# A decoder's first feed-forward as 39 gathered tiles instead of nine dense passes

## What was changed

FFN0 takes the form of FFN1. The shared part stays dense; the 4,096 pairs go in 39 tiles of up to 128 slots. The lists are made by step functions: from counts and prefix sums (`placea` to `placed`) follows where in an expert's order each tile's slots lie, and for every chunk of three tiles VectorE makes step functions of the slot number, which TensorE multiplies with the prefix counts; counting entries gives the token of each slot. The gates are gathered with the tokens, ScalarE scales each tile's result by them, and an indirect DMA adds the rows into one of three DRAM planes, which are cleared at the start; the addition of tile i waits for that of tile i - 3. Before SELF1 the three planes are loaded and added to `x`. GpSimd prepares the halves of the first layer's experts during SELF0 and CROSS0, as it does for the second layer's during SELF1.

```diff
-NW, NG, NY, NR, NX = 3, 16, 8, 4, 4
+NW, NG, NY, NR, NX = 3, 14, 8, 4, 4
+CHUNK = 3
+CHUNKS = TILES // CHUNK
+NSUM = 3
+ROW0 = D + E
...
-        put("logits", FFN1, h=1)
-        put("soft", FFN1)
-        put("top2")
-        put("rank", h=1)
-        put("inverse", h=1)
-        for x in shared[:2 * FT]:
-            put(*x)
-        shared = shared[2 * FT:]
-        side = [(("gT", FFN1, 0), 1)]
+        put("logits", ph, h=1)
+        put("soft", ph)
+        side = [(("gT", ph, 0), 1)]
         for tb in range(B):
-            side += [(("bias", FFN1, tb), 1)] + ([(("gT", FFN1, tb + 1), 1)] if tb + 1 < B else [])
+            side += [(("bias", ph, tb), 1)] + ([(("gT", ph, tb + 1), 1)] if tb + 1 < B else [])
+        lists = []
+        if ph == FFN0:
+            side += cross1_context()
+            for k in BITS:
+                put("bit", k)
+                put("bsum", k, h=1)
+                put("passed", k)
+                for x in shared[:1]:
+                    put(*x)
+                shared = shared[1:]
+            put("choose", h=1)
+            for x in ("a", "b", "c", "d"):
+                put("place" + x, h=1)
+            lists = [("list", c) for c in range(CHUNKS)]
+            for x in lists[:AHEAD // CHUNK]:
+                put(*x, h=1)
+            lists = lists[AHEAD // CHUNK:]
+        else:
+            put("top2")
+            put("rank", h=1)
+            put("inverse", h=1)
+            for x in shared[:2 * FT]:
+                put(*x)
+            shared = shared[2 * FT:]
         extra = [(x, 0) for x in shared]
-        put("gathered", 0, h=1)
+        put("gathered", ph, 0, h=1)
         for i in range(TILES + LAG):
             if i % 2 == 0 and i + 2 < TILES:
-                put("gathered", i // 2 + 1, h=1)
+                put("gathered", ph, i // 2 + 1, h=1)
+            if i % CHUNK == 1 and lists:
+                put(*lists[0], h=1)
+                lists = lists[1:]
             if i < TILES:
-                put("rup", i)
+                put("rup", ph, i)
             if i >= LAG:
-                put("rdown", i - LAG)
-            if i % 4 == 3 and side:
+                put("rdown", ph, i - LAG)
+            if (i % 4 == 3 if ph == FFN1 else i % 2) and side:
                 put(*side[0][0], h=side[0][1])
                 side = side[1:]
             elif i > LAG and extra:
...
-    left = ffn(FFN0, cross0_tail, self_head(SELF1) + self1_lead)
-    run(merge(self1, left, 4))
+    ffn(FFN0, cross0_tail)
+    put("sum", 0)
+    run(norm(SELF1, 0))
+    later = [x for b in range(1, B) for x in [(("sum", b), 0)] + norm(SELF1, b)]
+    run(merge(self_head(SELF1) + self1_lead, later, 2))
+    run(self1)
     run(merge(cross1_steps, self1_tail, 4))
-    ffn_sparse(cross1_tail)
+    ffn(FFN1, cross1_tail)
+    for b in range(B):
+        put("final", b)
...
+        tokens0 = nc.dram_tensor("tokens0", (NT * P, ROW0), F32).ap()
         tokens1 = nc.dram_tensor("tokens1", (NT * P, D), F32).ap()
-        halves = nc.dram_tensor("halves", (E, 2, P, 2, F), F16).ap()
+        halves = nc.dram_tensor("halves", (2, E, 2, P, 2, F), F16).ap()
+        sums = [nc.dram_tensor(f"sums{k}", (NT * P + P, D), F32).ap() for k in range(NSUM)]
...
-            load_expert(0)
+            for k in range(NSUM):
+                zero_row = a["zq"][0, 0:2 * D].bitcast(F32).partition_broadcast(NT * P + P)
+                sp.dma_start(sums[k], zero_row).then_inc(sem("sums_cleared"), 16)
...
+                if key == ("sum", 0):
+                    for i in range(TILES - NY, TILES):
+                        row_stored(sp, FFN0, i)
+                    for b in range(B):
+                        load_back0(b)
...
+            PREPARE_AT = {("mT", SELF0, 6): (0, 1), ("mT", SELF0, 10): (2, 3), ("mT", SELF0, 13): (4,), ("mT", CROSS0, 2): (5,),
+                          ("mT", CROSS0, 6): (6,), ("mT", CROSS0, 10): (7,), ("mT", CROSS0, 13): (8,),
+                          ("mT", SELF1, 1): (9,), ("mT", SELF1, 2): (10, 11), ("mT", SELF1, 6): (12,),
+                          ("mT", SELF1, 10): (13, 14), ("mT", SELF1, 12): (15,), ("mT", SELF1, 14): (16, 17)}
...
+            def prepare(n):
+                ly, e = divmod(n, E + 1)
+                to = 1 - ly if e else ly
+                if n:
+                    pool.wait_ge(sem("halves_low"), 2 * n)
+                if e != 1 and n:
+                    pool.wait_ge(sem("halves_stored"), 16 * 4 * (ly * E + max(e - 1, 0)))
+                if ly and not e:
+                    pool.wait_ge(sem("mx_filled"), routed_down(FFN0, TILES - 1))
                 if not e:
                     for half in (0, 32):
-                        eng.dma_start(w1f[half:half + E, :], a["b1r"]).then_inc(sem("b1_loaded"), 16)
-                    pool.wait_ge(sem("b1_loaded"), 32)
+                        eng.dma_start(w1f[half:half + E, :], a["b1r"][ly]).then_inc(sem("b1_loaded"), 16)
+                    pool.wait_ge(sem("b1_loaded"), 32 * (ly + 1))
+                    pool.wait_ge(sem("rstd_ready"), finished["ln"])
+                    pool.wait_ge(sem("cl_ready"), finished["proj"])
                     high = w2f[:].bitcast(F16)[:, 0:F]
                     eng.tensor_copy(b1r[0:E, :], w1f[0:E, :]).then_inc(sem("bias_split"), 1)
                     eng.tensor_copy(high[32:32 + E, :], w1f[32:32 + E, :]).then_inc(sem("bias_split"), 1)
-                    pool.wait_ge(sem("bias_split"), 2)
+                    pool.wait_ge(sem("bias_split"), 3 * ly + 2)
                     eng.tensor_tensor(b1r[32:32 + E, :], w1f[32:32 + E, :], high[32:32 + E, :], ALU.subtract)\
                        .then_inc(sem("bias_split"), 1)
-                    pool.wait_ge(sem("bias_split"), 3)
-                eng.dma_start(w1f[:], a["w1"][1, e + 1]).then_inc(sem("expert_loaded"), 16)
-                eng.dma_start(w2f[:], a["w2"][1, e + 1]).then_inc(sem("expert_loaded"), 16)
-                pool.wait_ge(sem("expert_loaded"), 32 * (e + 1))
-                eng.tensor_copy(w1h[:, 0, :], w1f[:]).then_inc(sem("halves_high"), 1)
-                eng.tensor_copy(w2h[:, 0, :], w2f[:]).then_inc(sem("halves_high"), 1)
-                pool.wait_ge(sem("halves_high"), 2 * e + 1)
-                eng.tensor_tensor(w1l[:, 0, :], w1f[:], w1h[:, 0, :], ALU.subtract).then_inc(sem("halves_low"), 1)
-                pool.wait_ge(sem("halves_high"), 2 * e + 2)
-                eng.tensor_tensor(w2l[:, 0, :], w2f[:], w2h[:, 0, :], ALU.subtract).then_inc(sem("halves_low"), 1)
-                pool.wait_ge(sem("halves_low"), 2 * e + 2)
-                for second, low, half in ((0, 0, w1h), (0, 1, w1l), (1, 0, w2h), (1, 1, w2l)):
-                    eng.dma_start(halves[e, second, :, low], half[:, 0, :]).then_inc(sem("halves_stored"), 16)
-            def gather(i):
-                eng.indirect_dma_start(gathered[:, i % NG, :], None, tokens1[:, :],
+                    pool.wait_ge(sem("bias_split"), 3 * ly + 3)
+                eng.dma_start(w1f[:], a["w1"][ly, e]).then_inc(sem("expert_loaded"), 16)
+                eng.dma_start(w2f[:], a["w2"][ly, e]).then_inc(sem("expert_loaded"), 16)
+                pool.wait_ge(sem("expert_loaded"), 32 * (n + 1))
+                eng.tensor_copy(w1h[:, to, :], w1f[:]).then_inc(sem("halves_high"), 1)
+                eng.tensor_copy(w2h[:, to, :], w2f[:]).then_inc(sem("halves_high"), 1)
+                pool.wait_ge(sem("halves_high"), 2 * n + 1)
+                eng.tensor_tensor(w1l[:, to, :], w1f[:], w1h[:, to, :], ALU.subtract).then_inc(sem("halves_low"), 1)
+                pool.wait_ge(sem("halves_high"), 2 * n + 2)
+                eng.tensor_tensor(w2l[:, to, :], w2f[:], w2h[:, to, :], ALU.subtract).then_inc(sem("halves_low"), 1)
+                if e:
+                    pool.wait_ge(sem("halves_low"), 2 * n + 2)
+                    for second, low, half in ((0, 0, w1h), (0, 1, w1l), (1, 0, w2h), (1, 1, w2l)):
+                        eng.dma_start(halves[ly, e - 1, second, :, low], half[:, to, :]).then_inc(sem("halves_stored"), 16)
...
+            def gather(ph, i):
+                to, rows, n = gather_slot(ph, i), (tokens0, tokens1)[LAYER[ph]], (ROW0, D)[LAYER[ph]]
+                pool.wait_ge(sem("slots_known"), i // CHUNK + 1 if ph == FFN0 else CHUNKS + 1)
+                eng.indirect_dma_start(gathered[:, to, 0:n], None, rows[:, :],
                                        bass.IndirectOffsetOnAxis(ap=source[:, i:i + 1], axis=0))\
-                    .then_inc(sem(f"gathered{i % NG}"), 16)
+                    .then_inc(sem(f"gathered{to}"), 16)
...
+                    ph, i = args
+                    k = linear(ph, i)
+                    mx_emptied(pool, at[key]["mx"])
+                    pool.wait_ge(sem("targets_known"), i // CHUNK + 1 if ph == FFN0 else CHUNKS + 1)
+                    at_row = bass.IndirectOffsetOnAxis(ap=target[:, i:i + 1], axis=0)
+                    if ph == FFN0:
+                        if i >= NSUM:
```

(154 more changed lines are left out.)

363 lines of the change are left out of this document (204 added, 159 removed).

## What the kernel has to compute

```python
def _L0_ffn_ref(x, gate_weight, W1, b1, W2, b2, Ws1, bs1, Ws2, bs2):   # E = 8, F = 512, CAPACITY = 2
    xf = x.reshape(-1, Dd)                                             # 2048 x 128
    scores = softmax(xf @ gate_weight.T, axis=-1).T                    # 8 x 2048
    vals, idx = top_k(scores.reshape(-1), S * CAPACITY)                # 4096 pairs
    eidx, tidx = idx // S, idx % S
    gate = zeros((E, S)).at[eidx, tidx].add(vals)
    h = gelu(einsum('sd,edf->esf', xf, W1) + b1[:, None, :])
    y = einsum('esf,efd->esd', h, W2) + b2[:, None, :]
    return einsum('es,esd->sd', gate, y) + gelu(xf @ Ws1 + bs1) @ Ws2 + bs2

x = x + _L0_attn_ref(_layernorm(x), ...)      # SELF0
x = x + _L0_xattn_ref(ctx, ..., _layernorm(x), ...)   # CROSS0
x = x + _L0_ffn_ref(_layernorm(x), ...)       # FFN0
x = x + _L1_attn_ref(_layernorm(x), ...)      # SELF1
x = x + _L1_xattn_ref(_layernorm(x), ...)     # CROSS1
x = x + _L1_ffn_ref(_layernorm(x), ...)       # FFN1
```

## Baseline

| | |
|---|---|
| time, median of 3 | 1180.07 us (1170.36 to 1183.91) |
| profiled execution: time, span | 1175.63 us, 1173.8 us |
| TensorE busy | 982.1 us (84%) |
| VectorE busy | 784.8 us (67%) |
| ScalarE busy | 703.1 us (60%) |
| GpSimd busy | 348.4 us (30%) |
| moved by DMA | 67.47 MB, mean 57 GB/s |
| granted TensorE clock, mean | 0.907 |

### One profiled run, no edit

The page is one execution under the profiler, slowest core; times in us unless marked ns, Lnnn a source line. Parts: engine busy times, 40 slices in busy tenths (PEclk is TensorE's granted clock), DMA queues, the critical chain, the costliest instruction groups (busy, mean ns, idle before and its releaser), DMA issues.

```text
span 1173.8 us, 23962 instructions
## 1 busy us (share of the span) xinstructions
PE 982.1 (84%) x8098; PEld 520.0 (44%) x8098; DVE 784.8 (67%) x1869; ACT 703.1 (60%) x1277; POOL 348.4 (30%) x375
## 2 busy tenths in 40 slices
PE   3989888898899778899997889898888999739872
PEld 1122222223455356677763322222224777529871
DVE  3777789873445567777676778778846565585544
ACT  1366676767666657578873478677774443615551
POOL 5100302030100535356643261205240000017772
PEclk8586799979999979899998789899999999859997
DMA  7030102001110000001101022112110000017875
GB/s 226 1 96 9 55 11 72 20 1 33 50 32 15 19 10 19 11 28 28 28 12 46 14 87 68 37 51 86 51 55 1 1 10 19 10 64 227 275 240 181
DMA packets 50441, 67.47 MB, mean 57 GB/s; under 512 B 6646, under 2 KB 33559, under 8 KB 50132
## 3 DMA queue, kind: packets, MB, share of 16 engines
q1 hardware_dynamic: 44948, 52.40, 14.7%
q0 software_dynamic: 5376, 13.54, 3.6%
HBM read 49.20 MB, written 17.24 MB: 57 GB/s over the span
## 4 chain that ended last, share of the span: by engine, by line
PE 54%; DVE 14%; issue 5%; ACT 4%; DMA 3%; POOL 2%; SPq 1%; POOLq 0%; DVEq 0%; ACTq 0%
PE pv L1408 8%; PE mx L1354 5%; PE small L1282 4%; PE small L1284 4%; PE small L1283 4%; DVE mneg L1709 4%; PE mx L1282 3%; PE mx L1284 3%; PE mx L1283 3%; PE small L1384 3%; PE small L1415 1%; DVE xn L1667 1%; PE small L1443 1%; PE mx L1503 1%; PE pv L1405 1%
## 5 line engine op out<-in xcount | busy, mean ns | idle before, releaser
L1164 ACT ACTIVATE pt<-small 128x512 f32<-128x512 f32 (+1 forms) x608 | 330.2, 598 | 182.7 <-PE small L1384 111.2
L1709 DVE TENSOR_REDUCE mneg<-mx 128x1 f16<-128x512 f32 x512 | 322.9, 685 | 84.6 <-PE mx L1354 82.9
L1354 PE MATMUL mx<-ks,qs 32*128 32x512 f16 x512 | 136.9, 423 | 49.4 <-DVE mneg L1709 31.3
L1408 PE MATMUL pv<-pt,va 128*32 128x512 f32 x1024 | 156.0, 685 | 3.0 <-ACT pt L1164 2.8
L1214 ACT ACTIVATE pt<-small,b 128x512 f32<-128x512 f32 x160 | 109.8, 688 | 75.1 <-PE small L1284 67.7
L1354 PEld LDWEIGHTS mx<-ks,qs 32*128 32x128 f16 x512 | 32.0, 92 | 232.8 <-issue 210.7
L1384 PE MATMUL small<-qm,ks 32*128 32x512 f16 x512 | 128.4, 413 | 7.2 <-ACT pt L1164 7.1
L992 POOL TENSOR_TENSOR rstd<-veps,minus_half 128x4 f32<-128x4 f32 x24 | 24.7, 1030 | 365.1 <-DVE veps L1656 365.1
L779 POOL TENSOR_TENSOR cross<-pt,cross 128x512 f16<-128x512 f32 x54 | 63.8, 1184 | 74.1 <-ACT cross L1087 43.9
L1282 PE MATMUL mx<-w2h,cross 128*128 128x128 f16 x432 | 80.6, 223 | 2.7 <-DVE mneg L1709 1.7
L1006 POOL TENSOR_TENSOR cl<-cf,ch 128x512 f16<-128x512 f32 (+1 forms) x21 | 23.9, 1140 | 198.2 <-ACT ch L1087 198.2
(11 more groups left out here) (303 smaller groups left out, 2307.4 us busy)
## 6 DMA issues: line engine op xcount, KB each, us to landing
ks<-halves SPq DMA_DIRECT2D x26, 256.0 KB
qs<-halves SPq DMA_DIRECT2D x26, 256.0 KB
qs<-planes SPq DMA_DIRECT2D x48, 128.0 KB, 2.2
planes<-ch SPq DMA_DIRECT2D x40, 128.0 KB, 2.4
w1f<-halves SPq DMA_DIRECT2D x13, 256.0 KB
w2f<-halves SPq DMA_DIRECT2D x13, 256.0 KB
w1f<-in_w SPq DMA_DIRECT2D x10, 256.0 KB, 2.6
w2f<-in_w SPq DMA_DIRECT2D x10, 256.0 KB, 2.6
```

What stands on the lines that cost most here:

```text
L1164: eng.activation(pt[0:rows, t % NPT, :], small[0:rows, score_bank[u], :], ACT.Exp, scale=scale)\
L1354: mm(mx[:, u % NMX, :], qs[r, slot_of[ph, n], tile(qt)], ks[r, ks_slot[ph, n], :], start=True, stop=True)\
L1408: last = mm(out, vals, pt[:, t, :], start=kt == 0, stop=kt == QT - 1)
L1709: eng.tensor_reduce(mneg[:, n % 2, qt, r:r + 1], mx[:, u % NMX, :], AX.X, ALU.max, negate=True)\
```

## Expected

TensorE was taken to bound the dense first feed-forward (busy 173.85 of 190 us). Search end 465, gathers 495, tiles 609, load and sums 615, first value product 657 instead of 669: 12 us less, predicting 1168 us, range 1138 to 1200.

## Timing with the edit

Slower: a run takes 8.0% more time than it did.

The changed kernel takes 1273.85 us (median of 4; 1262.87 to 1283.89) against 1175.21 us of the kernel before (median of 4): ratio 1.0803, 95% interval 1.0678 to 1.0928. The change makes the kernel 8% slower, and the time lies outside the range of the prediction (1138 to 1200). Some executions of a kernel run in a slower state, at a lower clock: 1283.89 is one, the ratios here leave them out, and the trace of the run with the zeroed tile comes from one (1209.19 us).

A forecast was written before the change was run, and what follows sets the result against it.

The forecast's parts named there:

- the expert splits: Earlier attention stages: the splits move onto GpSimd there, expected to cost little; no size given.
- Search: Routing's bit search in the first feed-forward: starts at 419.20 us, estimated to end at 465 us.
- Lists: After the search: 14 us for the places and 16 us for the first four lists; gathers begin near 495 us.
- Tiles: First feed-forward's 39 gathered tiles: 114 us, against 110 in the second feed-forward, ending at 609 us.
- the strongest way to the other side: VectorE's list work and DRAM additions slow each tile 0.9 us: 35 us more, about 1203 us; slower by over 1%: 0.28.
- The seam: Before the next attention: load and sums to 615 us, norm, projections, stores 23, maxima 15, first product about 4: 657 us.
- 22 maxima at 685 ns: Leading row maxima of the next attention, now serial instead of overlapping the dense tail: 15 us.
- The gain of 12 us: Next attention's first value product comes at 657 us instead of 669.

## Afterwards

### Why the prediction was wrong

**The main cause: the planes are cleared ahead of everything else, and slowly.** Three planes of 1.1 MB are filled from one row of 512 bytes in DRAM, on the queue that the first attention's stores and loads use, and ahead of them. In the trace the DMA engines are busy at 77% and move 36 GB/s, because one row is read 6,528 times: pieces of the same size from 256 rows went at 198 GB/s. Why a row that is read over and over is slow stays open. Issuing the three transfers takes 41.59 us, the next issues 37.03 us, and the first row maximum comes at 114.15 us instead of 25.82: 88 us in which TensorE idles, and 86.9 us is what the span of the profiled execution grew by. The kernel before, with this clearing alone, took 1275.34 us, ratio 1.0809, as much as the whole change (1273.85 us, 1.0803). With the same transfers cut in slices and put behind the loads, the changed kernel took 1196.82 us (ratio 1.0214); with the clearing at its place but from 256 rows 1213.15 (1.0321), from a zeroed tile on the chip 1192.76 (1.016).

**The step that failed is the first one: the sum began with the routing.** The prediction took 419.20 us, the begin of the search, as a fixed point and said of the stages before it only that the expert splits move there and should cost little. The diff shows the clearing, three transfers ahead of the loop that issues the attention's stores; no term was put up for it, and it moved the first row maximum, and with it the begin of the search (504.87 instead of 419.20), by 86 to 88 us. Nothing in the rows of the kernel before gave its pace, but its place alone was a reason to price it.

**Search: right.** A search of fifteen steps was to end some 46 us after its begin; it took 47.7 (504.87 to 552.54).

**Lists: better than forecast.** 30 us were given to places and first lists; the first gather starts 18.5 us after the search (571.05), and by the diff GpSimd waits for the first chunk's list only and not for four.

**Tiles: mis-sized.** 114 us were given from the first gather to the load of the rows; it took 131.8 (571.05 to 702.88), while the second feed-forward took 110.2 in the same run. With plain stores instead of additions the stretch to the first load's issue fell from 131.9 to 115.2 us and the kernel by 17.6 us: the additions into DRAM are nearly all of what was missing, 1.59 us of GpSimd each instead of 0.99 and the waits behind them. The prediction had named them as the strongest way to the other side, at 0.9 us a tile; they cost about 0.43 (16.7 us over 39 tiles), so that the rival was right in kind and was not what made the loss.

**The seam: mis-sized.** From the load of the planes to the next attention's first value product the prediction summed 48 us; it took 55.9 (702.88 to 758.73). VectorE's timeline there, with the leading maxima (`mneg`, the next attention's first row maxima) among the sums and norms of the next batch row:

```profile
727.97 1.29 DVE L1789 TENSOR_REDUCE mneg<-mx 128x1 f16<-128x512 f32 x2 [4.53 <-PE mx L1388]
...
730.33 1.28 DVE L1789 TENSOR_REDUCE mneg<-mx 128x1 f16<-128x512 f32 x2
731.52 2.13 DVE L2081 TENSOR_TENSOR x<-x,on 128x512 f32<-128x512 f32 x3
733.87 1.29 DVE L1789 TENSOR_REDUCE mneg<-mx 128x1 f16<-128x512 f32 x2 [0.21 <-DVE x L2081]
735.08 0.86 DVE L1732 BATCH_NORM_STATS2 stats<-x 128x6 f32<-128x128 f32 x4
```

The prediction priced 22 maxima at 685 ns, as if VectorE did nothing else; from the first of them to the first value product it is 30.8 us (727.97 to 758.73), where maxima and the way to the product were given 19. The load, sums, norm and projections ahead of them took 25.1 where 29 were given.

**Not in the prediction: the clock of the serial stretches.** From the begin of the search to the first gather, and again in the seam, TensorE was granted 0.50, its lower level of 1.2 GHz; in the dense form it was busy for 173.85 of 190 us at 0.97. The rows of the changed kernel (stretch; length; busy PE, PEld, DVE, ACT, POOL; clock, DMA share, GB/s):

```profile
504.87:571.05 66.18, 35.63 (x212) 26.75 (x212) 38.37 (x238) 5.58 (x8) 4.57 (x4) 0.50 0.04 10
```

```profile
703.00:758.70 55.70, 23.34 (x80) 7.73 (x82) 37.20 (x95) 10.15 (x17) 6.34 (x6) 0.50 0.28 80
```

What this costs no run shows; in both stretches VectorE is busier than TensorE.

**So the routed form gains next to nothing here even without the clearing.** From the search to the next attention's first value product the prediction gave 238 us against 249.7; it took 253.9. The gain of 12 us went into the additions and the seam. Counted from the last row maximum of the cross-attention to the end, the changed kernel took 791.8 us and the kernel before 797.4; but the dense form took 794.5 when only the clearing was put in, so that a gain of this size is not clear of the spread of single executions.

What stays of the loss when the clearing is out of the way was measured only together with other delays: 1.0214 with the slices, which still run in the first stage, and 1.016 with the tile on the chip, where the first row maximum still comes 9.1 us late (34.9 us). A gain is in neither. With the slices the span is 17.5 us longer than in the kernel before (1191.3 against 1173.8): the two attention stages ahead of the search, where GpSimd now also splits the experts, take 23.9 us more and what follows 6.4 less. In the cross-attention, from its first to its last row maximum, these splits are a likely cause: it took 90.4 us in the kernel before and 90.7 there with the clearing alone, both without splits, and 94.8 to 102.3 in every run that has them (94.9 in the change itself); no run took them away alone. In the first attention, from its first row maximum to the first one of the cross-attention, the cause stays open. It took 260.2 us in the kernel before and 268.4 there with the clearing alone; with the splits it took 259.8 in the change itself, 275.1 with the slices (25.8 to 300.9) and 276.0 with the clearing done ahead of it from a block of 128 KB (39.1 to 315.1). The granted clock was 0.82 and 0.78 in the two longest, 0.83 in the kernel before and 0.86 in the change; no run tells it from the splits.

### What to carry to other kernels

Read a diff from the first instruction on, not from the stage that it is named after: whatever a change adds ahead of the first loads and stores of a queue delays all that waits for them, however far away its use is. Clear DRAM from a zeroed tile on the chip, or at least from many rows, on all engines, and behind the loads that the start waits for (each of these was measured by itself, not together). And when work moves to a place where nothing overlaps it, price every operation that shares its engine there, and the dearer form of a store (here an addition) on the engine that issues it.

### What the runs showed of the hardware

- Many reads of one row of 512 bytes in DRAM are slow: 36 GB/s with the DMA engines 77% busy, 198 GB/s at 73.5% from 256 rows in pieces of the same size, 319 GB/s from a tile on the chip. A high busy share of the DMA engines says nothing on what they move; the GB/s beside it do: the one-row clearing moved 36 GB/s at a share of 0.82 in the changed kernel and at 0.44 in the kernel before.
- Slow transfers hold up the issues on their queue: the three of the clearing took 41.59 us and the next two 37.03, where a store's issue takes 0.6 us otherwise; from the tile on the chip the three took 8.31 us.
- The order of the dimensions of a transfer decides how many engines work on it: with 2 entries in the outermost one the busy share of the 16 engines was 0.14, about two engines' work, at 43 GB/s; with 128 entries it was 0.73 at 198 GB/s. Spread rows at a share of 0.14 moved more than one row at 0.82 (36 GB/s).
- An indirect DMA that adds takes GpSimd 1.59 us to issue, one that stores 0.99.
